# ScalarE normalizes a finished tile behind its copy of the numerators, in the second head's step of a pair

**Profile.** One profiled execution on the slowest core, in us unless ns is written; L12 is line 12 of the kernel. 1 busy time (PEld: TensorE's weight loads), 2 busy tenths in 40 slices (PEclk: granted clock), 3 DMA queues, 4 the chain that ended last, 5 costly groups with the idle time before them and its releaser, 6 DMA issues.

```text
span 695.4 us, 13521 instructions
## 1 busy us (share of the span) xinstructions
PE 642.0 (92%) x3968; PEld 502.7 (72%) x3968; DVE 545.2 (78%) x949; ACT 384.5 (55%) x580; POOL 281.7 (41%) x372
## 2 busy tenths in 40 slices
PE   3699888888888879999999999999999999999997
PEld 2455445444444443799889999999999999999996
DVE  6468678777676666487788998989989989986797
ACT  4577666666676656331546556556465565563320
POOL 5568666666566632100433243343444442411000
PEclk9799999999998889899999999999999999999999
DMA  3546645333343311003689999999999999973892
GB/s 107 172 144 213 187 138 167 115 113 112 118 121 109 113 47 61 16 1 126 197 243 306 291 290 288 299 296 290 298 276 306 283 301 286 286 240 114 294 371 92
DMA packets 88067, 136.07 MB, mean 196 GB/s; under 512 B 10872, under 2 KB 48248, under 8 KB 88032
## 3 DMA queue, kind: packets, MB, share of 16 engines
q1 hardware_dynamic: 80672, 111.53, 52.6%
q0 software_dynamic: 7360, 24.12, 10.5%
HBM read 99.70 MB, written 20.97 MB: 174 GB/s over the span
## 4 chain that ended last, share of the span: by engine, by line
PE 56%; DVE 5%; issue 1%; ACT 1%; POOL 0%; ACTq 0%; DVEq 0%; POOLq 0%
PE ps_h L1664 11%; PE ps_h L1665 11%; PE ps_h L1666 11%; PE ps_y L1684 6%; PE ps_y L1685 6%; PE ps_y L1686 6%; PE ps_o L775 1%; DVE x L1528 1%; PE ps_r L1709 1%; DVE g_f L1342 1%; PE ps_d L794 1%; DVE x L1373 1%; PE ps_r L1742 0%; DVE g_lo L1351 0%; PE ps_l L1699 0%
## 5 line engine op out<-in xcount | busy, mean ns | idle before, releaser
L1664 PE MATMUL ps_h<-x_hi,w_hi 128*128 128x256 f32 x744 | 210.3, 283 | 0.6 <-DVE g_f L1342 0.4
L1665 PE MATMUL ps_h<-x_lo,w_hi 128*128 128x256 f32 x744 | 209.7, 282 | 0.0
L1666 PE MATMUL ps_h<-x_hi,w_lo 128*128 128x256 f32 x744 | 208.8, 281 | 0.0
L1664 PEld LDWEIGHTS ps_h<-x_hi,w_hi 128*128 128x128 f32 x744 | 133.9, 180 | 4.9 <-issue 3.1
L1665 PEld LDWEIGHTS ps_h<-x_lo,w_hi 128*128 128x128 f32 x744 | 133.7, 180 | 1.4
L1666 PEld LDWEIGHTS ps_h<-x_hi,w_lo 128*128 128x128 f32 x744 | 134.5, 181 | 0.0
L602 DVE TENSOR_REDUCE qmax<-ps_max 128x1 fp32r<-128x512 f32 x128 | 84.4, 681 | 60.7 <-PE ps_max L734 59.4
L1140 POOL DMA_INDIRECT ys<-y_sb,slots_out x46 | 53.5, 1163 | 98.7 <-ACT y_sb L1251 86.2
L86 DVE TENSOR_TENSOR w_lo<-w_f,w_hi 128x1408 fp32r<-128x1408 f32 x48 | 75.7, 1617 | 2.1 <-ACT w_hi L75 1.3
L1684 PE MATMUL ps_y<-w_hi,g_hi 128*128 128x512 f32 x186 | 74.8, 402 | 1.0 <-DVE g_lo L1351 0.9
L734 PE MATMUL ps_max<-k_hl,q_hi 128*128 128x512 f32 x128 | 54.9, 453 | 20.0 <-POOL k_hl L376 11.7
(11 more groups left out here) (185 smaller groups left out, 1222.7 us busy)
## 6 DMA issues: line engine op xcount, KB each, us to landing
w_f<-in_L_ffn_w_dram SPq DMA_DIRECT2D x46, 704.0 KB, 4.6
w_f<-in_L_ffn_w_dram SPq DMA_DIRECT2D x23, 512.0 KB
xt<-x_rows SPq DMA_DIRECT2D x176, 64.0 KB
xd<-in_x_dram SPq DMA_DIRECT2D x64, 128.0 KB, 2.6
kd<-in_ctx_dram SPq DMA_DIRECT2D x64, 128.0 KB, 2.7
w_f<-in_L_ffn_w_dram SPq DMA_DIRECT2D x23, 192.0 KB
k_rows<-in_ctx_dram SPq DMA_DIRECT2D x64, 64.0 KB, 2.0
x<-in_x_dram SPq DMA_DIRECT2D x8, 512.0 KB, 3.7
```

What stands on the lines that cost most here:

```text
L1664: nc.tensor.matmul(acc, hi[:, c, cols], x_hi[b][:, c, :], start=c == 0, stop=False)
L1665: nc.tensor.matmul(acc, hi[:, c, cols], x_lo[b][:, c, :], start=False, stop=False)
L1666: last = nc.tensor.matmul(acc, lo[:, c, cols], x_hi[b][:, c, :], start=False, stop=c == KC - 1)
```

**Timings so far.**

| | before |
|---|---|
| time, median of 3 | 697.53 us (697.43 to 697.91) |
| time of the profiled execution | 697.14 us |
| its span | 695.4 us |
| TensorE (PE) busy over the span | 642.0 us, 92% |
| VectorE (DVE) busy | 545.2 us, 78% |
| ScalarE (ACT) busy | 384.5 us, 55% |
| GpSimd (POOL) busy | 281.7 us, 41% |
| granted TensorE clock, 60 to 75 us | 1.00 |
| the same, 75 to 105 us | 0.89 |
| the same, 105 to 120 us | 1.00 |
| the same, 120 to 180 us | 0.89 |
| the same, 180 to 195 us | 1.00 |
| the same, 195 to 270 us | 0.89 to 0.94 |
| TensorE busy from 120 to 135 us | 12.75 of 15 us |

**Reference program.**

```python
def reference(x, ctx_2048, itok_B_779_1933, ...):
    # attention: per batch and head, over 64 channels
    #   s = SCALE * log(k_length); attn = softmax(s * q^T k); out = attn v
    x = x + _L0_xcond_ref(_layernorm(x), ctx_2048, ctx_2048, itok_B_779_1933)
    # 8 experts, the best 2 of each token, and one shared expert
    #   y_e = (silu(x w1_e) * (x w3_e)) w2_e
    x = x + _L0_ffn_ref(_layernorm(x), gate_w, w1, w2, w3, sw1, sw2, sw3)
    return x
```

**Modification.**

`tile_norm(i - 3)` leaves the end of step `p = 0` of pair `i` and is issued in step `p = 1` of the same pair, directly behind `numerators(i - 1)` and ahead of `keys_high`. Since `numerators` is the first operation of step `p = 1`, the two trade places on ScalarE's queue. In the first ten pairs, the rounding of a piece of the shared weights (`piece_high`, behind each step) also comes ahead of both. Only the last pair, `i = NT - 1`, keeps `tile_norm` in its step `p = 0`.

```diff
             if p and within(i, p, -3):
                 numerators(i - 1)
+            if p and within(i, p, -7):
+                tile_norm(i - 3, 1 - b)
             prepared = (i + 1, 1) if p == 0 else (i + 2, 0)
             if within(i, p, 3):
                 keys_high(*prepared)
@@
             if within(i, p, 2):
                 max_row(i + 1, p)
-            if p == 0 and within(i, p, -6):
+            if isinstance(i, int) and i == NT - 1:
                 tile_norm(i - 3, 1 - b)
             if p and within(i, p, -9):
                 tile_copy(i - 4)
```

**Estimate beforehand.** The prediction took attention to be bound by a loop of waits between ScalarE, GpSimd and TensorE; 1.7 us a pair, with the last pairs gaining less, brings 16 us over some ten pairs: 681.5 us, within 677 to 690 us.

**Effect.** The edit saved 2.6% of the run time.

The changed kernel takes 679.38 us (677.76 to 680.12) against 697.48 us, a ratio of 0.974 (95% interval 0.972 to 0.976): 18.1 us less. The two profiled executions differ by 17.3 us in span, and 17.0 us of that are there when the last tile has been normalized, at the end of the attention; the experts behind it only start earlier.

The account below looks back on a forecast made before the run.

Parts of the forecast that it names:

- That the pair is a loop of waits and no engine is full: Attention stage: a pair takes as long as a loop of waits between ScalarE, GpSimd and TensorE; no engine is full.
- That TensorE's earlier start counts only in part: Weighing of values: starts 2.3 us earlier, ends 4.0 us earlier; next keys only about 1.8 us earlier, awaiting ScalarE's queries.
- That the clock falls behind the wait: TensorE's weighing behind the copy wait: 3.63 us against 1.94 us, clock fallen to half, costing 1.7 us more.
- That the copy no longer stands between `tile_norm` and the next keys: ScalarE's queue: the 0.57 us copy moves into idle time, freeing next keys and exponents; about 0.5 us a pair.
- The pair's length of 14.6 us and a gain of 1.7 us: Attention pairs: 15.05 us at full clock less the copy's 0.5 us or so; 16.3 us before.
- The way in which it could have failed: Idle time and clock fall move before next scores: near 697.5 or 700 us; chances 0.08 within 0.2%, 0.05 slower.
- That the experts only start earlier: Experts behind the attention: bound by TensorE, they just start earlier.

**Why the prediction was right in its direction and size, and where its terms were off.**

**The outcome and its main cause.** 681.5 us was forecast, within 677 to 690 us, and 679.4 us measured, 18.1 us under the kernel before. The change put ScalarE's copy of the numerators into the time in which ScalarE was idle, waiting for the scale that GpSimd makes for `tile_norm`. That gave two things of about the same size. TensorE's clock stopped falling behind its wait for that copy: when TensorE was merely kept at work through the wait, with the order before left as it was, the kernel took 687.1 us, 10.3 us less. And the queue between GpSimd's scale and the next keys became shorter: at full clock a pair of heads took 15.28 us before and 14.40 us after in the six pairs in which a piece of the shared weights had been rounded there too, and 15.05 and 14.58 us in the four without a piece. Over ten pairs that is 6 x 0.88 + 4 x 0.47 = 7.2 us of the 16.8 us won there; the other 9.6 us is what falls of the clock cost, 11.7 us before and 2.1 us after, counted as what the longer pairs took over these lengths.

**That the pair is a loop of waits and no engine is full:** right. With TensorE's wait put back into the changed kernel, up to the end of the next keys' rounding, but filled with repeated products, the time stayed at 679.3 us, while TensorE had four more products in each of eleven pairs.

**That TensorE's earlier start counts only in part:** right, and more so than was said. The prediction took 2.3 us for the wait and 1.7 us for the clock off TensorE's weighing, and let 1.8 us a pair reach the next keys. The early start itself is worth 0.2 us a pair at most: with the wait put back and filled, pairs took 14.60 to 14.84 us beside 14.4 to 14.6 us. With the same wait left bare the kernel took 690.3 us, 11.0 us more than with the filled one; between these two only the idle engine differs.

**That the clock falls behind the wait:** right. Before, the weighing behind the 2.31 us wait took 3.63 us instead of 1.94 us, and the granted clock was 0.89 to 0.94 over most 15 us stretches; it has two levels, 1.2 and 2.4 GHz, so such a stretch is a mix of both. The Trainium skill says in "TensorE: Matmul & The Clock Gate", section "HAM oscillation — how this bites in real kernels", that TensorE, left waiting for data between groups of products, was clocked down again in each such wait of one kernel, so that each next group started at the low clock. This case's trace agrees in part. The clock falls at these waits, which are for another engine, and pairs took 16.5 to 16.9 us where it fell and 15.05 to 15.3 us where it held; but it did not fall at each of them, and the next group did not always start low: in the changed kernel the first product behind a wait of 1.71 us still took 0.50 us, as it does at full clock, and only the scores behind it became slow.

**That the copy no longer stands between `tile_norm` and the next keys:** right in kind, and the term was too small. The prediction took about 0.5 us a pair from the copy and left out of its sum the piece of the weights that stood in the same place in six pairs. With the pieces alone put back behind `tile_norm` the kernel took 683.1 us, 3.7 us more; the undisturbed pairs lost 0.4 to 0.5 us each, about 2.6 us in six, and the clock fell in two of the first ten pairs, as it did without the pieces. ScalarE ran its queue in order: it stood idle for 3.15 us in front of `tile_norm` and took the copy, whose input was there, only 0.72 us behind `tile_norm`'s start. The Trainium skill calls ScalarE's queue strictly first in, first out in "Perfetto Trace Analysis", section "Tensor Engine Instruction (MATMUL, LD_WEIGHTS)"; this case's trace agrees.

**The pair's length of 14.6 us and a gain of 1.7 us:** the mean was met, 14.68 us after 16.36 us. It was met by two misses that cancel, so that the mean came out so close is luck: the early pairs came to 14.4 us, because of the piece, and two of the later ones to 15.4 and 15.7 us, because the clock still fell there. The prediction took 1.25 us a pair for the clock (16.3 less 15.05) and 0.5 us for the queue; in the mean of the ten pairs they gave about 0.96 and 0.72 us.

**The way in which it could have failed**, that TensorE's idle time moves in front of the next scores and the clock falls there: this happened, in two pairs of ten. TensorE now waits 12.7 us in ten pairs for the next queries, and behind one such wait of 1.71 us a product of the scores took 1.91 us instead of 1.10 us. These waits are shorter than the ones before, 1.27 us in the mean after 2.03 us. When 0.5 us of spare copy was put on ScalarE's queue they came to 1.8 us in the mean, the clock fell in three of the first ten pairs, and the kernel took 688.8 us.

**That the experts only start earlier:** right. At the end of the attention the two traces differ by 17.0 us, over the whole span by 17.3 us.

**What to carry to other kernels.**

When an engine's queue holds a wait for a slow producer, look at what is queued behind it whose input is long there; moving it ahead of the wait shortens the path behind the producer by the time that it held the queue (here 0.5 us for the copy and 0.4 to 0.5 us for a piece of the weights, in each pair), and everything else that stood in the same place comes along and has to be counted. A wait of TensorE that other waits hide can still cost through the clock: compare the same product's duration behind the wait and elsewhere, and test it by filling the wait with repeated products, which took 10.3 us off the kernel before without any reordering. Where pairs of one loop come in two lengths, take the mean gain apart into the change of the undisturbed length and the change in how many are disturbed.

**What the runs showed of the hardware that was not expected.**

The clock does not fall behind every equal wait. With TensorE made to wait for `tile_norm`, two waits of 0.77 us were followed by a weighing of 1.94 us and one of 3.47 us, and in the changed kernel the clock fell behind a wait of 1.71 us in front of the scores and held behind one of 1.74 us in the next pair; in the kernel before it held behind a wait of 2.34 us for the copy and fell behind one of 2.31 us in the next pair. The times of single executions spread from 684.0 to 691.4 us with the spare copy, and from 678.7 to 679.8 us with the full wait filled, whose clock stayed at 1.00 from 75 to 225 us. With the spare copy the mean granted clock of the fastest execution was 0.979 and that of the slowest 0.970, so the clock goes with the spread; which waits it fell behind was traced in only one execution of each. A fall cost 0.8 to 1.7 us of a pair of about 14.5 us.
